# Expert block results are written to a DRAM table by choice number and summed at the end, instead of being added into the output block by block

## The chip, the cores and the metric

The kernel runs on one core of a Trainium2 chip, in one launch. The time is device microseconds of that core, the median of repeated runs. PE is the matrix engine (TensorE), ACT is ScalarE, DVE is VectorE, POOL is GpSimd and SP is the sync engine, which here only issues transfers. A transfer issued by SP or POOL is carried by 16 DMA engines.

## The reference

Two layers of a small model on 1,024 tokens (2 x 512) of 256 numbers. Each layer adds an attention branch and a feed-forward branch to x. The change touches the last part of the second layer, the mixture of experts:

```python
logits = x_flat @ Wr.T
top_logits, top_idx = jax.lax.top_k(logits, TOP_K)          # TOP_K = 2 of 8 experts
probs = jax.nn.softmax(top_logits, axis=-1)
cw = jnp.zeros((T, NUM_EXPERTS), x_flat.dtype)
cw = cw.at[jnp.arange(T)[:, None], top_idx].add(probs)
hg = jnp.einsum('eih,th->eti', Wg, x_flat)
hu = jnp.einsum('eih,th->eti', Wu, x_flat)
y = jnp.einsum('ehi,eti->eth', Wd, jax.nn.silu(hg) * hu)
return jnp.einsum('eth,te->th', y, cw)
...
return residual + moe_out
```

## The kernel before

The program is one list, `ORDER`, that every engine walks in the same order; each engine runs the steps that are its own, in order, and waits on counters of the others. The attention stages end at about 621 us of the span. What follows is the block stage, to the end.

Each of the 1,024 tokens has two choices (experts), so there are 2,048 (token, choice) pairs. They are sorted by expert into a DRAM table `sorted_rows` of `BLOCKS` = 23 blocks of 128 rows; a block belongs to one expert, and rows that no pair fills are padding. A row (`ROW` = 258 numbers) holds the token's 256 numbers, its share (the softmax weight, column `D`) and the row number at which its result belongs (column `D + 1`). The table is first filled from a tile `blank` (zero numbers, zero share, a spare row number), long before; then step ("put", 0) scatters the rows of the first choices with 8 indirect transfers of POOL, and ("put", 1) those of the second.

For block i the steps are these:

- SP, `block_weights(i)`: reads the expert's number out of `owner_i` into a register and loads that expert's gate, up and down weights (1.5 MB) into `wb[i % 4]`. The buffer must be free, which is when the result of block i - 4 has been taken (tally `by`).
- SP, `block_rows(i)`: loads the 128 rows of the block (129 KB) into `xg[i % 4]`. The buffer is free when the transfer that carries the result of block i - 4 away has landed, since that reads its row numbers from `xg`.
- ("bx", i): PE transposes the rows, ACT rounds them (`xh`), DVE takes the rest (`xl`).
- ("bw", i, half): ACT rounds half the gate and up weights (`wh`), DVE takes the rest (`wl`).
- ("gu", i): PE multiplies by gate (half 0) and up (half 1), 12 matmuls; ACT takes the silu (`bsg`), DVE multiplies (`bhm`).
- ("ht", i): PE transposes `bhm`, ACT copies it out (`hT`).
- ("dn", i): PE multiplies by the down weights, DVE scales by the share into `ys`, and POOL adds the 128 rows of `ys` into the output in DRAM with an indirect transfer that adds (`compute_op=ALU.add`, line 2094).

The order over blocks, which decides what waits for what on each engine:

```python
for i in range(BLOCKS):
    if i + 1 < BLOCKS:
        ORDER += [("bx", i + 1), ("bw", i + 1, 0)]
    ORDER.append(("gu", i))
    if i + 1 < BLOCKS:
        ORDER.append(("bw", i + 1, 1))
    if i >= 1:
        ORDER.append(("dn", i - 1))
    ORDER.append(("ht", i))
```

So on PE the rows of block i + 1 are transposed before the products of block i, and on DVE the result of block i - 1 is scaled after both weight halves of block i + 1. The output starts as the residual, written by SP (`residual(c)`) when attention is done; the adds then run one after the other, each waiting for the one before to land (counter `s_add`). `ys` has two buffers.

Of the kernel before, what the change touches and what calls it, by code (L numbers as in the profile page):

```python
# [22 lines left out]
F32 = mybir.dt.float32  # L23
F32R = mybir.dt.float32r
BF16 = mybir.dt.bfloat16
I32 = mybir.dt.int32
# [4 lines left out]
P = 128  # L31
# [73 lines left out]
def build(nc, orders, w_pack, t_pack, c_pack, r_pack, e_pack, vec_pack, bias_pack, x_in, out):  # L105
    from contextlib import ExitStack
    ctx = ExitStack()
    with ctx:  # L108
# [6 lines left out]
        def sem(name):  # L115
            return ctx.enter_context(nc.semaphore(name))
# [84 lines left out]
        for s in range(2):  # L201
# [6 lines left out]
                        ("Osb", [CH], F32), ("mtok", [TPC, 12], BF16), ("mT", [2, CH], BF16),  # L208
                        ("route", [sum(n for _, n in ROUTE)], F32), ("blank", [ROW], F32), ("choice", [NT, 2], F32),
                        ("share", [2, NT], F32), ("hot", [2, NE, NT], F32), ("both", [NE * NT], F32),  # L210
# [6 lines left out]
                        ("wrh", [256], F32R), ("wrl", [256], F32R)], x1_at)  # L217
        pta, _ = plan([("PTa", [4, 1280], F32)], mlp_at)

        moe, o = plan([("wb0", [EW], F32), ("wb1", [EW], F32), ("xg", [NXG, ROW], F32), ("ys", [2, D], F32)], slot_at[0])  # L220
        assert o <= slot_at[0] + 32768
# [9 lines left out]
        assert o <= mlp_at + 20480  # L231
        moe.update(m)
        wb = [moe[f"wb{i}"] for i in range(NWB)]
        L1 = {**l1, **l1a, **l1b, **l1c, **pta}
        CONSTS = 16 * (len(CONST) + 2)
# [17 lines left out]
        banks = [ctx.enter_context(nc.psum_tensor(f"bank{i}", [P, CH], F32)) for i in range(8)]  # L253
        pieces = nc.dram_tensor("pieces", [4, 3, 512, CH], BF16).ap()
        sorted_rows = nc.dram_tensor("sorted_rows", [BLOCKS * P, ROW], F32).ap()

# [7 lines left out]
        s_stack = [[sem(f"stack{i}_half{j}_loaded") for j in range(2)] for i in range(2)]  # L264
        s_out = sem("residual_written")
        s_route = sem("routing_constants_loaded")
# [3 lines left out]
        s_xg = [sem(f"block_rows{i}_loaded") for i in range(NXG)]  # L270
        s_add = sem("block_added_to_output")
        dve_chain = tally("dve_chain")
# [59 lines left out]
        bht = tally("block_hidden_turned")  # L332
        by = tally("block_result")


# [198 lines left out]
        for i in range(BLOCKS):  # L534
# [7 lines left out]
            ORDER.append(("ht", i))  # L542
        ORDER.append(("dn", BLOCKS - 1))

        def spare(c, i):
# [40 lines left out]
        def _(sp):  # L586
# [27 lines left out]
            for j in range(n0, LAST_JOB["qkv0"] + 1):  # L614
# [68 lines left out]
            def residual(c):  # L683
                for pr in range(2):
                    sp.wait_ge(*dproj.upto(("wout", 2 + c, pr)))
                sp.dma_start(out[c * CH:(c + 1) * CH, :].rearrange("(t p) d -> p t d", p=P),
                             X[:, c * TPC:(c + 1) * TPC, :]).then_inc(s_out, 16)
# [679 lines left out]
        def _(dve):  # L1367
# [403 lines left out]
            for it in ORDER:  # L1771
# [135 lines left out]
                elif op == "bw":  # L1907

                    _, i, half = it
                    dve.wait_ge(*wsh.upto((i, half)))  # L1910
                    if half == 0:
                        dve.wait_ge(s_wb[i % NWB], 16 * (i // NWB + 1))
                    nc.vector.tensor_tensor(moe["wl"][:, i % 2, half], raw_half(i, half), moe["wh"][:, i % 2, half].bitcast(F32),  # L1913
                                            ALU.subtract).then_inc(*wsl.tick((i, half)))
                elif op == "gu":

                    i = it[1]
                    dve.wait_ge(*mm.upto(("gu", i, 1)))
                    dve.wait_ge(*bgate.upto(i))
                    if i >= 2:  # L1920
                        dve.wait_ge(*mm.upto(("ht", i - 2)))
                    nc.vector.tensor_tensor(moe["bhm"][:, i % 2, :], moe["bsg"][:, i % 2, :], banks[2 + i % 2][:], ALU.mult)\  # L1922
                        .then_inc(*bhid.tick(i))
                elif op == "dn":

                    i = it[1]
                    dve.wait_ge(*mm.upto(("dn", i)))
                    if i >= 2:
                        dve.wait_ge(s_add, 16 * (i - 1))
                    nc.vector.tensor_scalar(moe["ys"][:, i % 2, :], banks[5 + 2 * (i % 2)][:, 0:D],  # L1930
                                            moe["xg"][:, i % NXG, D:D + 1], None, ALU.mult).then_inc(*by.tick(i))


        @block.gpsimd
        def _(pool):
# [73 lines left out]
            for it in ORDER:  # L2009
# [32 lines left out]
                elif op == "ones":  # L2042

                    if it[1] == 0:
                        pool.wait_ge(*y.upto(SWS[-1]))
                        for a in range(2):
                            nc.gpsimd.memset(L1[f"Va{a}"][:, :, :, HD:HD + 1], 1.0).then_inc(*ones_set.tick("v" if a else "v0"))
                        pool.wait_ge(*ones_set.upto("v"))
                        nc.gpsimd.memset(L1["blank"][:, 0:D + 1], 0.0).then_inc(*blank_set.tick("zero"))
                        nc.gpsimd.iota(L1["blank"][:, D + 1:D + 2].bitcast(I32), [[0, 1]], base=NT * P, channel_multiplier=1)\  # L2050
                            .then_inc(*blank_set.tick("rows"))
# [23 lines left out]
                elif op == "put":  # L2075
# [3 lines left out]
                    pool.wait_ge(*share_set.upto(j))  # L2079
                    pool.wait_ge(s_blank, 16)  # L2080
                    for g in range(NT):
# [16 lines left out]

# [91 lines left out]
```

## Time and profile before

| | |
|---|---|
| median of 3 runs (826.84 to 829.37) | 828.6 us |
| the profiled execution | 826.01 us |
| its span, first to last instruction | 824.2 us |
| mean granted TensorE clock | 0.882 of full |
| PE busy | 612.5 us (74%) |
| DVE busy | 533.1 us (65%) |
| ACT busy | 319.6 us (39%) |
| POOL busy | 276.2 us (34%) |
| the block stage, from its first row transposes (621.6 us) to the end | 202.6 us |

Busy shares are averages over stages with different limits. The block stage is a quarter of the span, and there what is read is not who is busy but who waits for whom in one round of the loop. A clock of 1.00 is 2.4 GHz, 0.50 is 1.2 GHz; TensorE gets only these two, and a share between them is a mean over time.

### The profile page before, as it was taken

The numbers are of one execution on the slowest core, as the hardware profiler recorded it, in microseconds if no ns is written. First come the engines' busy times: TensorE is split into PE (matmuls) and PEld (weight loads), VectorE is DVE, ScalarE is ACT, GpSimd is POOL, SyncE is SP. The second block draws the span as 40 slices with busy tenths as digits, with TensorE's granted clock in tenths as the row PEclk, the third lists the DMA queues.
The fourth block names the chain that finished last, engine by engine and source line by source line (L and its number), as shares of the span: only waits on it lengthen the run. The fifth ranks groups of instructions, "written<-read, shape, count | busy, mean of one in ns | idle before, by whom it ended". The sixth has DMA issues, their size and how long they took to land. (4 is left out here: it accounts for less than half of the span.)

```text
span 824.2 us, 10815 instructions
## 1 busy us (share of the span) xinstructions
PE 612.5 (74%) x3698; PEld 431.1 (52%) x3698; DVE 533.1 (65%) x1109; ACT 319.6 (39%) x581; POOL 276.2 (34%) x240
## 2 busy tenths in 40 slices
PE   3922578787768699966799888887878676767675
PEld 3711346455526578863455544543436565655554
DVE  6779988888687666838688687776317343533532
ACT  1476433222102223532366455453356333433432
POOL 3147477545466433647500100102500121121122
PEclk9965889997679999995599999998989999898988
DMA  6111100000112004499856435000382676666672
GB/s 183 39 41 49 61 1 1 0 1 0 27 48 72 5 1 120 121 172 246 123 69 83 62 55 73 8 3 27 112 284 74 194 233 198 206 222 199 201 239 25
DMA packets 43141, 79.86 MB, mean 97 GB/s; under 512 B 4624, under 2 KB 35408, under 8 KB 40144
## 3 DMA queue, kind: packets, MB, share of 16 engines
q1 hardware_dynamic: 39008, 74.05, 34.5%
q0 software_dynamic: 4080, 5.13, 3.9%
q8 instruction: 30, 0.49, 0.3%
q14 instruction: 23, 0.19, 0.1%
HBM read 63.46 MB, written 15.51 MB: 96 GB/s over the span
## 5 line engine op out<-in xcount | busy, mean ns | idle before, releaser
L1662 DVE TENSOR_REDUCE small<-bank 128x1 f32<-128x256 f32 (+3 forms) x256 | 107.6, 482 | 12.6 <-PE bank L922 11.6
L1913 DVE TENSOR_TENSOR wl<-wb,wh 128x1024 fp32r<-128x1024 f32 x46 | 56.1, 1222 | 91.6 <-ACT wh L1349 91.6
L2094 POOL DMA_INDIRECT out<-ys,xg x23 | 35.6, 1549 | 186.9 <-DVE ys L1930 173.9
L1349 ACT CAST wh<-wb 128x1024 fp32r<-128x1024 f32 x46 | 47.8, 1042 | 78.3 <-DMA wb<-e_pack 78.3
L920 PE MATMUL bank<-Ks,Qs 96*128 96x256 bf16 (+3 forms) x256 | 67.5, 331 | 5.3 <-DVE small L1662 3.7
L1974 POOL TENSOR_TENSOR al<-hm,ah 128x512 fp32r<-128x512 f32 (+1 forms) x28 | 40.9, 1462 | 90.6 <-ACT ah L1201 90.6
L947 PE MATMUL bank<-Qs,Ks 99*128 99x512 bf16 (+3 forms) x256 | 61.3, 316 | 9.4 <-issue 5.9
L1238 ACT ACTIVATE PTa<-bank 128x512 f32<-128x512 f32 (+1 forms) x96 | 44.0, 529 | 35.7 <-PE bank L949 31.2
L1238 ACT ACTIVATE PTb<-bank 128x512 f32<-128x512 f32 (+1 forms) x96 | 44.0, 530 | 32.5 <-PE bank L949 24.7
L922 PE MATMUL bank<-maskb,identb 128*128 128x128 bf16 x256 | 55.8, 237 | 0.0
L1533 DVE TENSOR_TENSOR_SCAN S<-AT,U 128x512 f32<-128x512 f32 x32 | 50.2, 1567 | 8.2 <-POOL QS L1992 7.9
L947 PEld LDWEIGHTS bank<-Qs,Ks 99*128 99x128 bf16 x256 | 25.9, 101 | 53.9 <-issue 34.2
L717 PE MATMUL bank<-ident,bhm 128*128 128x128 f32 x92 | 17.7, 324 | 48.3 <-DVE bhm L1922 48.3
L1992 POOL TENSOR_TENSOR QS<-QT,S 128x512 f32<-128x512 f32 x32 | 45.6, 1433 | 10.6 <-DVE S L1533 10.6
L949 PE MATMUL bank<-identb,maskb 128*128 128x128 bf16 x256 | 48.9, 228 | 0.0
L723 PE MATMUL bank<-XTh,wgu 128*128 128x512 f32 x64 | 33.2, 519 | 18.9 <-DVE hm L1487 18.9
L873 PE MATMUL bank<-QS,selt 128*128 128x512 f32 x64 | 41.5, 739 | 5.5 <-POOL QS L1992 4.9
L723 PE MATMUL bank<-wh,xh 128*128 128x512 f32 x92 | 44.3, 481 | 1.3 <-issue 1.3
L1201 ACT CAST ah<-hm 128x512 fp32r<-128x512 f32 (+1 forms) x28 | 17.3, 618 | 71.1 <-DVE hm L1487 71.1
L2074 POOL TENSOR_TENSOR X<-X,XA 128x1024 f32<-128x1024 f32 x2 | 4.7, 2371 | 118.8 <-DVE XA L1702 118.8
L723 PE MATMUL bank<-wb,hT 128*128 128x256 f32 x184 | 43.6, 379 | 0.7 <-ACT hT L1363 0.7
L723 PE MATMUL bank<-wh,xl 128*128 128x512 f32 x92 | 41.2, 448 | 0.0
(327 smaller groups left out, 1681.6 us busy)
## 6 DMA issues: line engine op xcount, KB each, us to landing
wb<-e_pack SPq DMA_DIRECT2D x23, 1536.0 KB, 6.6
pieces<-P SPq DMA_DIRECT2D x12, 512.0 KB, 9.9
Qs<-pieces SPq DMA_DIRECT2D x48, 128.0 KB, 5.4
Ks<-pieces SPq DMA_DIRECT2D x48, 128.0 KB, 6.0
stg<-w_pack SPq DMA_DIRECT2D x18, 256.0 KB, 2.7
wf<-t_pack SPq DMA_DIRECT2D x12, 256.0 KB, 2.7
sorted_rows<-blank SPq DMA_DIRECT2D x1, 2967.0 KB, 12.7
xg<-sorted_rows SPq DMA_DIRECT2D x23, 129.0 KB, 2.0
```

What stands on the lines that cost most here:

```text
L723: last = nc.tensor.matmul(outap, a, b_, start=start and i == 0, stop=stop and i == n - 1, **kw)
L873: nc.tensor.matmul(banks[2][:], L0["selt"][:, o:o + P], L0["QS"][:, i % 2, :], start=dd == 0, stop=dd == 7).then_inc(*red.tick(i))
L920: nc.tensor.matmul(banks[b][:, o:o + w], Q[0:96, h, i * P:(i + 1) * P], K[0:96, h, 0:w], start=True, stop=False)
L922: last = nc.tensor.matmul(banks[b][:, o + w - P:o + w], identb[:], maskb[:], start=False, stop=True)
L947: nc.tensor.matmul(banks[b][:, o:o + w], K[0:99, h, j * P:(j + 1) * P], Q[0:99, h, j * P:CH], start=True, stop=False)
L949: last = nc.tensor.matmul(banks[b][:, o:o + P], maskb[:], identb[:], start=False, stop=True)
L1238: nc.scalar.activation(pt[:, g % 4, lo_:lo_ + w], banks[b][:, 0:w], ACT.Exp).then_inc(*ex.tick((g, i_)))
L1349: nc.scalar.copy(moe["wh"][:, i % 2, half], raw_half(i, half)).then_inc(*wsh.tick((i, half)))
L1533: nc.vector.tensor_tensor_scan(L0["S"][:, i % 2, :], L0["AT"][:, c * CH:(c + 1) * CH], L0["U"][:, i % 3, :], 0.0, ALU.mult, ALU.add).then_ ...
L1662: last = nc.vector.tensor_reduce(mxv[:, i, h:h + 1], banks[b][:, o:o + w], AX.X, ALU.max, negate=True)
L1913: nc.vector.tensor_tensor(moe["wl"][:, i % 2, half], raw_half(i, half), moe["wh"][:, i % 2, half].bitcast(F32), ALU.subtract).then_inc(*ws ...
L1992: nc.gpsimd.tensor_tensor(L0["QS"][:, i % 2, :], L0["QT"][:, c * CH:(c + 1) * CH], L0["S"][:, i % 2, :], ALU.mult).then_inc(*qs.tick(i))
```

## The change

The results no longer meet in the output. A new DRAM table `results` has one row for each (token, choice) pair (2,048) and one for each of the 2,944 rows of `sorted_rows` as spare places for padding. A block's result is scattered there with a plain indirect write. At the end SP reads the first 2,048 rows back into `yt`, DVE adds first and second choices to the residual, which has stayed in `X`, and SP writes the output. With that:

- `ys` has 4 buffers and each buffer its own counter (`s_res`), so the writes don't wait for each other;
- in SP's program `block_weights(i)` now comes ahead of `block_rows(i)`, and `residual` is gone;
- the row number of a second choice is its token's plus 1,024, set by POOL between the two puts;
- each padding row has its own spare number, so the fill of `sorted_rows` is two transfers: 256 numbers a row, and the last two of each row.

```diff
@@ SP @@
-                    sp.wait_ge(s_add, 16 * (i - NXG + 1))
+                    sp.wait_ge(s_res[i % NXG], 16 * (i // NXG))
...
-            for i in range(2):
+            for i in range(NWB - 1):
                 block_weights(i)
                 block_rows(i)
-            block_weights(2)
-            block_rows(2)
-            block_rows(3)
-            residual(0)
-            block_weights(3)
-            residual(1)
-            for i in range(NXG, BLOCKS):
+            block_rows(NXG - 1)
+            block_weights(NWB - 1)
+            for i in range(NWB, BLOCKS):
+                block_weights(i)
                 block_rows(i)
-                block_weights(i)
-            sp.wait_ge(s_out, 2 * 16)
-            sp.wait_ge(s_add, BLOCKS * 16)
+            for i in range(NXG):
+                sp.wait_ge(s_res[i], 16 * ((BLOCKS - 1 - i) // NXG + 1))
+            for h in range(NT // 2):
+                for j in range(2):
+                    r0 = (j * NT + 2 * h) * P
+                    sp.dma_start(moe["yt"][:, j, 2 * h:2 * h + 2, :], results[r0:r0 + 2 * P, :].rearrange("(t p) d -> p t d", p=P))\
+                        .then_inc(s_yt[h], 16)
+            for h in range(NT // 2):
+                sp.wait_ge(*summed.upto(h))
+                c, t0 = h // 2, h % 2 * 2 * P
+                sp.dma_start(out[c, t0:t0 + 2 * P, :].rearrange("(t p) d -> p t d", p=P), X[:, 2 * h:2 * h + 2, :])\
+                    .then_inc(s_out, 16)
+            sp.wait_ge(s_out, 16 * (NT // 2))
@@ SP, the fill @@
-            sp.dma_start(sorted_rows.rearrange("(b p) d -> p b d", p=P),
-                         L1["blank"][:].unsqueeze(1).broadcast_to([P, BLOCKS, ROW])).then_inc(s_blank, 16)
+            by_block = sorted_rows.rearrange("(b p) d -> p b d", p=P)
+            sp.dma_start(by_block[:, :, 0:D], L1["blank"][:].unsqueeze(1).broadcast_to([P, BLOCKS, D])).then_inc(s_blank, 16)
+            sp.dma_start(by_block[:, :, D:ROW], L1["spare"][:]).then_inc(s_blank, 16)
@@ DVE, step dn and the new step sum @@
-                    if i >= 2:
-                        dve.wait_ge(s_add, 16 * (i - 1))
-                    nc.vector.tensor_scalar(moe["ys"][:, i % 2, :], banks[5 + 2 * (i % 2)][:, 0:D],
+                    if i >= NXG:
+                        dve.wait_ge(s_res[i % NXG], 16 * (i // NXG))
+                    nc.vector.tensor_scalar(moe["ys"][:, i % NXG, :], banks[5 + 2 * (i % 2)][:, 0:D],
...
+                elif op == "sum":
...
+                    dve.wait_ge(s_yt[h], 32)
+                    link(nc.vector.tensor_tensor(x, x, moe["yt"][:, 0, 2 * h:2 * h + 2, :], ALU.add))
+                    nc.vector.tensor_tensor(x, x, moe["yt"][:, 1, 2 * h:2 * h + 2, :], ALU.add).then_inc(*summed.tick(h))
@@ POOL, steps put and dn @@
+                    if j == 1:
+                        pool.wait_ge(s_put[0], 16 * NT)
+                        nc.gpsimd.iota(rows[:, :, D + 1].bitcast(I32), [[P, NT]], base=NT * P, channel_multiplier=1)\
+                            .then_inc(*blank_set.tick("second"))
+                        pool.wait_ge(*blank_set.upto("second"))
...
-                    if i == 0:
-                        pool.wait_ge(s_out, 2 * 16)
-                    else:
-                        pool.wait_ge(s_add, 16 * i)
                     pool.wait_ge(s_xg[i % NXG], 16 * (i // NXG + 1))
                     nc.gpsimd.indirect_dma_start(
-                        out, bass.IndirectOffsetOnAxis(ap=moe["xg"][:, i % NXG, D + 1:D + 2].bitcast(U32), axis=0),
-                        moe["ys"][:, i % 2, :], None, bounds_check=(NT + 1) * P - 1, oob_is_err=True,
-                        compute_op=ALU.add).then_inc(s_add, 16)
+                        results, bass.IndirectOffsetOnAxis(ap=moe["xg"][:, i % NXG, D + 1:D + 2].bitcast(U32), axis=0),
+                        moe["ys"][:, i % NXG, :], None, bounds_check=(2 * NT + BLOCKS) * P - 1, oob_is_err=True).then_inc(s_res[i % NXG], 16)
```

SP's program at the start of the steady part (blocks 4 and 5), before. `TENSOR_LOAD owner_i` fills the register with the expert, the `ISA` rows compute the address with it, and the names in brackets are the counters that a row waits for.

```order
L681 DMA xg<-sorted_rows 128x258 [waits block_added_to_output]
L671 TENSOR_LOAD owner_i [waits block_result]
L671 ISA x2
L672 ISA
L672 DMA wb_162<-e_pack 128x3072
L681 DMA xg<-sorted_rows 128x258 [waits block_added_to_output]
L671 TENSOR_LOAD owner_i [waits block_result]
L671 ISA x2
L672 ISA
L672 DMA wb_163<-e_pack 128x3072
```

The same place after:

```order
L679 TENSOR_LOAD owner_i [waits block_result]
L679 ISA x2
L680 ISA
L680 DMA wb_163<-e_pack 128x3072
L689 DMA xg<-sorted_rows 128x258 [waits block_result0_put]
L679 TENSOR_LOAD owner_i [waits block_result]
L679 ISA x2
L680 ISA
L680 DMA wb_164<-e_pack 128x3072
L689 DMA xg<-sorted_rows 128x258 [waits block_result1_put]
```

The load of the rows of a block, which stood ahead of the load of its weights, now stands behind it, and the wait for the landed result stands with it.

The end of SP's program after (before, it ended with the loads of block 22 and one wait for the last add):

```order
L680 DMA wb_166<-e_pack 128x3072
L689 DMA xg<-sorted_rows 128x258 [waits block_result2_put]
L704 DMA yt<-results 128x2x256 [waits block_result2_put,block_result3_put,block_result1_put,block_result0_put]
L704 DMA yt<-results 128x2x256 x7
L709 DMA out<-X 128x2x256 [waits output_summed] x4
L108 UNCONDITIONAL_BRANCH [waits output_written]
```

Eight loads and four stores are new there, and all of them stand behind the landing of the last result.

## Rows read from the trace of the kernel before

**Rows 1.** Waits of SP, 640 to 800 us: total, times, longest

```profile
SPq L681 <- DMA out<-ys,xg: 131.5, 18, 8.0
```

**Rows 2.** Timeline of SP's queue in the block stage: start, us

```profile
640.17 0.35 SPq L672 DMA_DIRECT2D wb<-e_pack  x1
...
665.31 0.32 SPq L681 DMA_DIRECT2D xg<-sorted_rows  x1
666.38 0.35 SPq L672 DMA_DIRECT2D wb<-e_pack  x1
674.09 0.32 SPq L681 DMA_DIRECT2D xg<-sorted_rows  x1
...
798.02 0.35 SPq L672 DMA_DIRECT2D wb<-e_pack  x1
```

**Rows 3.** Timeline of ACT, DVE and POOL, one round: start, us

```profile
664.35 1.04 ACT L1349 CAST wh<-wb 128x1024 fp32r<-128x1024 f32 x1 [4.50 <-DMA wb<-e_pack]
...
668.31 0.48 DVE L1930 TENSOR_SCALAR ys<-bank,xg 128x256 f32<-128x256 f32 x1
...
669.57 1.54 POOL L2094 DMA_INDIRECT out<-ys,xg  x1 [7.16 <-DVE ys L1930]
...
681.75 1.04 ACT L1349 CAST wh<-wb 128x1024 fp32r<-128x1024 f32 x1 [4.44 <-DMA wb<-e_pack]
```

**Rows 4.** Timeline of DVE and PE with the weights at hand

```profile
633.96 0.48 DVE L1930 TENSOR_SCALAR ys<-bank,xg 128x256 f32<-128x256 f32 x1
...
634.18 0.38 PE L987 MATMUL bank<-ident,xg 128*128 128x128 f32 x2
...
637.20 1.89 PE L723 MATMUL bank<-wb,hT 128*128 128x256 f32 x8
...
639.14 0.47 DVE L1930 TENSOR_SCALAR ys<-bank,xg 128x256 f32<-128x256 f32 x1
```

**Rows 5.** Windows: stretch, its us, busy PE PEld DVE ACT POOL, clock, DMA share, GB/s

```profile
663.70:681.10 17.40, 12.38 (x53) 9.95 (x52) 7.55 (x10) 6.67 (x10) 3.09 (x2) 0.90 0.68 212
```

**Rows 6.** Landing times: weights; rows issued ahead of them, 637 to 800 us

```profile
wb<-e_pack SPq DMA_DIRECT2D x23, 1536.0 KB, 6.6
...
DMA to landing us min/median/max: 2.0/2.1/7.1
```

**Rows 7.** Timeline of PE after a wait: row transposes, down products

```profile
668.13 0.63 PE L987 MATMUL bank<-ident,xg 128*128 128x128 f32 x2
...
672.41 1.89 PE L723 MATMUL bank<-wb,hT 128*128 128x256 f32 x8
```

**Rows 8.** Landing of block 1's rows, issued at 603.51, 0.39 us after its weights

```profile
DMA to landing us min/median/max: 6.5/6.5/6.5
```

**Rows 9.** Landing times of the adds, 632 to 817 us

```profile
DMA to landing us min/median/max: 3.7/4.4/7.1
```

**Rows 10.** Landing of 512 KB of residual written alone; a 128x512 addition

```profile
DMA to landing us min/median/max: 2.9/2.9/2.9
...
621.79 0.69 DVE L1702 TENSOR_TENSOR X<-bank,X 128x512 f32<-128x512 f32 x1 [0.75 <-PE bank L723]
```

**Rows 11.** The fill of sorted_rows: issue, landing; SP's next transfers

```profile
321.46 0.38 SPq L619 DMA_DIRECT2D sorted_rows<-blank  x1
...
sorted_rows<-blank SPq DMA_DIRECT2D x1, 2967.0 KB, 12.7
...
344.13 2.00 SPq L625 DMA_DIRECT2D pieces<-P  x3
```

**Rows 12.** Timeline of DVE and POOL at the end; landing of the last add

```profile
808.22 0.48 DVE L1930 TENSOR_SCALAR ys<-bank,xg 128x256 f32<-128x256 f32 x1
...
815.55 0.48 DVE L1930 TENSOR_SCALAR ys<-bank,xg 128x256 f32<-128x256 f32 x1 [2.62 <-PE bank L723]
...
818.56 1.54 POOL L2094 DMA_INDIRECT out<-ys,xg  x1 [3.04 <-issue]
...
DMA to landing us min/median/max: 3.7/3.7/3.7
```

More of the change, by code:

```diff
@@ L208, in build @@
                         ("Osb", [CH], F32), ("mtok", [TPC, 12], BF16), ("mT", [2, CH], BF16),
-                        ("route", [sum(n for _, n in ROUTE)], F32), ("blank", [ROW], F32), ("choice", [NT, 2], F32),
+                        ("route", [sum(n for _, n in ROUTE)], F32), ("blank", [D], F32), ("choice", [NT, 2], F32),
                         ("share", [2, NT], F32), ("hot", [2, NE, NT], F32), ("both", [NE * NT], F32),
@@ L217, in build @@
                         ("wrh", [256], F32R), ("wrl", [256], F32R)], x1_at)
-        pta, _ = plan([("PTa", [4, 1280], F32)], mlp_at)
-        moe, o = plan([("wb0", [EW], F32), ("wb1", [EW], F32), ("xg", [NXG, ROW], F32), ("ys", [2, D], F32)], slot_at[0])
+        pta, o = plan([("PTa", [4, 1280], F32)], mlp_at)
+        l1d, _ = plan([("spare", [BLOCKS, 2], F32)], o)
+        moe, o = plan([("wb0", [EW], F32), ("wb1", [EW], F32), ("xg", [NXG, ROW], F32)], slot_at[0])
         assert o <= slot_at[0] + 32768
@@ L232, in build @@
         moe.update(m)
+        m, _ = plan([("yt", [2, NT, D], F32), ("ys", [NXG, D], F32)], region + 82944)
+        moe.update(m)
         wb = [moe[f"wb{i}"] for i in range(NWB)]
-        L1 = {**l1, **l1a, **l1b, **l1c, **pta}
+        L1 = {**l1, **l1a, **l1b, **l1c, **l1d, **pta}
         CONSTS = 16 * (len(CONST) + 2)
@@ L264, in build @@
         s_stack = [[sem(f"stack{i}_half{j}_loaded") for j in range(2)] for i in range(2)]
-        s_out = sem("residual_written")
+        s_out = sem("output_written")
         s_route = sem("routing_constants_loaded")
@@ L270, in build @@
         s_xg = [sem(f"block_rows{i}_loaded") for i in range(NXG)]
-        s_add = sem("block_added_to_output")
+        s_res = [sem(f"block_result{i}_put") for i in range(NXG)]
+        s_yt = [sem(f"results{i}_loaded") for i in range(NT // 2)]
         dve_chain = tally("dve_chain")
@@ L333, in build @@
         by = tally("block_result")
+        summed = tally("output_summed")
         units = [("ff", c) for c in range(NC)] + [("sw", c) for c in range(NC)]
@@ L543, in build @@
         ORDER.append(("dn", BLOCKS - 1))
+        ORDER += [("sum", h) for h in range(NT // 2)]
         def spare(c, i):
@@ L681, in block_rows @@
                 sp.dma_start(moe["xg"][:, i % NXG, :], sorted_rows[i * P:(i + 1) * P, :]).then_inc(s_xg[i % NXG], 16)
[L683 to L687, printed above, removed]
-            for i in range(2):
+            for i in range(NWB - 1):
                 block_weights(i)
                 block_rows(i)
-            block_weights(2)
-            block_rows(2)
-            block_rows(3)
-            residual(0)
-            block_weights(3)
-            residual(1)
-            for i in range(NXG, BLOCKS):
-                block_rows(i)
-                block_weights(i)
-            sp.wait_ge(s_out, 2 * 16)
-            sp.wait_ge(s_add, BLOCKS * 16)
+            block_rows(NXG - 1)
+            block_weights(NWB - 1)
+            for i in range(NWB, BLOCKS):
+                block_weights(i)
+                block_rows(i)
+            for i in range(NXG):
[11 more added lines that the diff above has]
+            sp.wait_ge(s_out, 16 * (NT // 2))
         @block.tensor
@@ L1927, in _ @@
                     dve.wait_ge(*mm.upto(("dn", i)))
-                    if i >= 2:
-                        dve.wait_ge(s_add, 16 * (i - 1))
-                    nc.vector.tensor_scalar(moe["ys"][:, i % 2, :], banks[5 + 2 * (i % 2)][:, 0:D],
+                    if i >= NXG:
+                        dve.wait_ge(s_res[i % NXG], 16 * (i // NXG))
+                    nc.vector.tensor_scalar(moe["ys"][:, i % NXG, :], banks[5 + 2 * (i % 2)][:, 0:D],
                                             moe["xg"][:, i % NXG, D:D + 1], None, ALU.mult).then_inc(*by.tick(i))
+                elif op == "sum":
+                    h = it[1]
+                    x = X[:, 2 * h:2 * h + 2, :]
+                    for pr in range(2):
+                        dve.wait_ge(*dproj.upto(("wout", 2 + h // 2, pr)))
+                    dve.wait_ge(s_yt[h], 32)
+                    link(nc.vector.tensor_tensor(x, x, moe["yt"][:, 0, 2 * h:2 * h + 2, :], ALU.add))
+                    nc.vector.tensor_tensor(x, x, moe["yt"][:, 1, 2 * h:2 * h + 2, :], ALU.add).then_inc(*summed.tick(h))
         @block.gpsimd
@@ L2048, in _ @@
                         pool.wait_ge(*ones_set.upto("v"))
-                        nc.gpsimd.memset(L1["blank"][:, 0:D + 1], 0.0).then_inc(*blank_set.tick("zero"))
-                        nc.gpsimd.iota(L1["blank"][:, D + 1:D + 2].bitcast(I32), [[0, 1]], base=NT * P, channel_multiplier=1)\
+                        nc.gpsimd.memset(L1["blank"][:], 0.0).then_inc(*blank_set.tick("zero"))
+                        nc.gpsimd.memset(L1["spare"][:], 0.0).then_inc(*blank_set.tick("shares"))
+                        pool.wait_ge(*blank_set.upto("shares"))
+                        nc.gpsimd.iota(L1["spare"][:, :, 1].bitcast(I32), [[P, BLOCKS]], base=2 * NT * P, channel_multiplier=1)\
                             .then_inc(*blank_set.tick("rows"))
@@ L2180, in program @@
                 for k, v in arrays.items()}
-        o = nc.dram_tensor("out", [(NT + 1) * P, D], F32, kind="ExternalOutput").ap()
+        o = nc.dram_tensor("out", [NC, CH, D], F32, kind="ExternalOutput").ap()
         build(nc, orders, out=o, **args)
@@ L2188 @@
     r = _run(nc, [arrays], core_ids=[0])
-    return r.results[0]["out"][:NT * P].reshape(NC, CH, D)
+    return r.results[0]["out"]
```

3 lines of the change are left out of this document (2 added, 1 removed).

## The prediction

> **What bounds the kernel now.** The change lies in the block stage, so the waits of that stage come first. SP waits there in nearly every block for the last add into the output to land, 131.5 us over 18 blocks [rows 1]. A wait of SP costs nothing by itself; the timeline of its queue says what stands behind it. In every round the load of a block's rows goes out, and the load of weights 1.07 us later (665.31, 666.38), because both stand in one program and the rows' load comes first [rows 2]. So the weights, whose own buffer has long been free, wait for an add too.
>
> The timelines of the other engines close the ring [rows 3]. Block numbers: the weights that land at 664.35 are block k's. ACT begins to round them at that moment, after 4.50 us idle; DVE, which takes both halves in turn, comes to the result of block k-2 at 668.31 and ends it at 668.79, 4.44 us after the landing; POOL starts its add at 669.57 (0.78); SP is released at 674.09 (4.52), issues the weights of block k+2 1.07 us on, and they land 6.6 us later, at 681.75. Sum 17.4 us for two blocks, 8.7 for one. Over the whole stage it is the same: from the first weights held back (640.17) to the last (798.02) there are 18 blocks in 157.9 us, 8.77 each [rows 2]. It is a chain of latencies, no engine: with weights at hand a block takes 5.18 us (633.96 to 639.14), PE running through [rows 4]; in the steady stage PE works 12.4 of 17.4 us and the DMA engines 0.68 of the time [rows 5].
>
> **What the change takes from this ring.** The weights now stand ahead of the rows and wait only for DVE's result of block j-4 (`by`). The landing of the result, POOL's start and the wait for the add leave their path. From the end of a result to the issue of weights stay the register load and address, 0.75 us (end of the rows' issue at 665.63 to 666.38). The ring through the weights alone would be 0.75 + 6.6 + 4.44 = 11.8 us for two blocks, 5.9 a block.
>
> **What it puts in.** The rows of block j are now issued behind its weights, and PE needs them early: in the written order ("bx", j) stands ahead of ("gu", j-1), ("dn", j-2) and ("ht", j-1) on PE. Before, they were issued ahead of the weights and landed in 2.1 us (median), when PE came for them half a microsecond later: issued 665.31, used 668.13 [rows 2, 6, 7]. The one row of before in which a block's rows were issued right behind its weights is block 1's: 6.5 us to land, to 610.0, where its weights, issued 0.39 us earlier, have about the median 6.6 us, to 609.7 [rows 6, 8]. So rows behind weights land 0.3 us after them. Nothing else binds first: the rows are issued when the result of block j-4 has landed, 0.78 + 3.7 to 4.4 us after `by`, alone they would land 2.1 us later, at 6.6 to 7.3; behind the weights it is 0.75 + 6.6 + 0.3 = 7.65 us after `by` [rows 3, 6, 9].
>
> From there PE must transpose the rows, run the 12 products of block j-1 and then the down products of j-2, before DVE can scale j-2: in the undisturbed stretch 634.18 to 639.61, 5.43 us [rows 4]. The ring through the rows is 7.65 + 0.1 + 5.43 = 13.2 us for two blocks, 6.6 a block. It is longer than the one through the weights, so of the 2.8 us a block that the weights free, 0.7 are lost to the rows.
>
> The Trainium skill, "DMA: Bandwidth & Descriptors", section on queues, rings and completion order, says that on each DMA engine descriptors are consumed in ring order; block 1's rows agree. Without that rule the sum would go by 5.9 a block, with it by 6.6.
>
> **The clock.** PE now waits inside the ring. After a wait of before the stretch from row transposes to down products took 4.28 us (668.13 to 672.41) against 3.02 (634.18 to 637.20) [rows 4, 7]: part of it ran at 1.2 GHz, and cost 1.26 us. That happened after about 3.5 us idle a block; now 6.6 - 5.2 = 1.4 us a block stay idle. Bounds: never, 6.6 a block; in every ring, (13.2 + 1.26)/2 = 7.2. I take half of the rings, **6.9 us a block**.
>
> **Other edits.** The plain write may land sooner or later than the add; the add's rows, 3.7 to 7.1 us [rows 9], are the nearest and bound it; below 5 us it is hidden under the weights. The DMA engines have 0.68 x 8.7 = 5.9 us of work a block, the adds included [rows 5], so at 6.9 they are 86% busy and the landing times may stretch a little; at 5.9 they would be full. The dropped residual writes (512 KB each) land in 2.9 us, under attention and block 0 [rows 10]. The new `iota` and the wait between the puts lie where DVE already had to wait for the first puts; block 0's rows were there before 612 and needed at 621.6, so nothing. Splitting the fill adds a transfer of 2,944 pieces of 8 bytes. From below it costs nothing; from above as long as the first fill, 12.7 us: 321.5 + 25.4 = 346.9 against the next large transfers at 344.1, 2.8 us of overlap [rows 11]. I take nothing.
>
> The same page, section Specifications, says that below 512 B the DMA engine reads, changes and writes. By that rule the small fill would be dear for its bytes; it gives no time, and no row of before shows such a fill, so the 2.8 us stay in the range.
>
> **The tail.** Before: end of the last result 816.03, end of the span 824.2, 8.2 us; the last add is issued at 818.56, lands 3.7 later at 822.3, and 1.9 us remain [rows 12]. After, from the end of the last result: POOL 0.78 and landing 3.7, 4.5; then 2 MB back from DRAM. By size, 129 KB in 2.1 us and 1,536 KB in 6.6 give 3.2 us for 1,000 KB, so 8.2 us [rows 6]. The last two additions at 0.69 and waits, 1.6. The last 256 KB out, between 2.1 and 2.9 (rows of 129 KB, residual of 512 KB), with its issue 2.6 [rows 6, 10]. Then 1.9 again. Sum 18.8, **19 us**, 10.8 more than before. No work is left that could hide it.
>
> **Sum.** Result 0 ends at 634.44, block 4's weights go out at 635.2 and result 2 ends 13.2 us after result 0, at 647.6. Results 2 to 20: 18 x 6.9 = 124.2, to 771.8. From result 20 to 22 no weights are awaited: 808.70 to 816.03, 7.3 us, so 779.1. Tail 19: span 798.1, against 824.2. Around the span lay 1.8 us (826.0), so 799.9 for this execution. The median of runs was 2.6 above the profiled one, as far as the runs lie apart; I add half: **801 us**.
>
> **Rivals.**
> - *The rows don't hold PE up* (they overtake, or PE's order leaves room): the ring through the weights, 5.9 a block. 646.2 + 18 x 5.9 + 7.3 + 19 = 778.7, so 782 us. For it: rows are small and usually land in 2.1 us. Against: block 1's. 0.14.
> - *Results land late.* The plain write takes more than 5 us; then rows are issued so late that they come after the weights: ring 0.78 + L + 2.1 + 0.1 + 5.43. With L = 7.1, the longest add, 15.5 for two, 7.75 a block: 649.9 + 139.5 + 7.3 + 19 = 815.7, 819 us. For it: more is in flight at once. Against: the adds met weights in flight as well and took 4.4. 0.17, mostly below 815.
> - *Slower than before.* The same wait, from L = 8.1 on: the period is then 8.3 a block, what the ring gives back no longer pays the tail of 10.8. With L = 9: 8.7 a block, 651.9 + 156.6 + 7.3 + 19 = 834.8, 838 us. No add took 8 us. 0.03.
> - *Nothing measurable changes*, the ring just long enough to pay the tail: 0.02.
> - The forecast, 6.5 to 7.3 a block, 794 to 808 us: 0.64.
>
> **How the numbers follow.** The likeliest gives 801. The range takes in the rows' rival from 783 on and the late landings up to 816; what is left out is about 0.1 to 0.2. The likeliest one's own range is 794 to 808. A difference under 0.3% (2.5 us) can't be told from none here. Faster 0.95, same 0.02, slower 0.03.
>
> **What would show it.** In the profile after: weights issued 0.8 us after DVE's result four blocks earlier, 6.6 to 7.2 us apart on average; PE, not ACT, waiting in the ring, at the row transposes (L987's successor) for the transfer of the rows; rows landing with the weights, 3 us or more after their issue instead of 2.1; SP's wait for a landed result still there but costing nothing; DMA share near 0.85; a tail of 19 us after the last result, 8 of it loads of `yt`. The prediction is wrong if ACT still waits for weights and PE never for rows (then 5.9 a block), if SP's wait for a result ends later than 5 us after the write's start (then the late rival), or if the tail is far from 19.

## The result: slightly slower, and the profile after

| | before | after |
|---|---|---|
| median of 12 runs | 828.38 us (825.9 to 832.74) | 834.87 us (830.64 to 837.2) |
| ratio after to before | | 1.0072, 95% interval 1.0052 to 1.0093 |
| span of the profiled execution | 824.2 us | 833.4 us |
| mean granted TensorE clock | 0.882 | 0.858 |

The prediction was 801 us. The kernel became 0.7% slower, 6.5 us by the medians; the two profiled executions, from which all rows come, lie 9.2 us apart. Where some runs of a kernel lie over 1.5% above its fastest, its ratio to the kernel before leaves them out, while its median holds them.

Who waits in the block stage now, 640 to 800 us of the changed kernel (total, times, longest):

```profile
DVE xl L1914 <- ACT xh L1348: 59.0, 18, 5.9
...
PE bank L996 <- DMA xg<-sorted_rows: 42.9, 9, 5.0
```

and of SP's queue in the same stretch:

```profile
SPq L679 <- DVE ys L1939: 68.6, 9, 8.4
SPq L689 <- DMA results<-ys,xg: 66.0, 10, 6.8
```

ACT no longer waits for weights. PE waits for the rows (L996 is the transposes of `xg`), 9 times in 18 blocks and about 5 us each; and SP waits 66 us for a landed result, which was forecast to cost nothing. The timeline of SP's queue, which answers to [rows 2]:

```profile
662.03 0.33 SPq L689 DMA_DIRECT2D xg<-sorted_rows  x1
663.11 0.34 SPq L680 DMA_DIRECT2D wb<-e_pack  x1
663.50 0.43 SPq L689 DMA_DIRECT2D xg<-sorted_rows  x1
672.62 0.34 SPq L680 DMA_DIRECT2D wb<-e_pack  x1
679.62 0.33 SPq L689 DMA_DIRECT2D xg<-sorted_rows  x1
680.71 0.34 SPq L680 DMA_DIRECT2D wb<-e_pack  x1
681.09 0.43 SPq L689 DMA_DIRECT2D xg<-sorted_rows  x1
```

Between weights (672.62) and the rows of the same block (679.62) lie 7.0 us, and the next weights stand behind those rows, at 680.71. Blocks now come in pairs, 17.6 us for two here (662.03 to 679.62). POOL's writes of the results show the pairs too, and where the period is read: result 4 and result 20 (16 blocks).

```profile
672.66 0.97 POOL L2115 DMA_INDIRECT results<-ys,xg  x1 [11.48 <-DVE ys L1939]
677.83 0.97 POOL L2115 DMA_INDIRECT results<-ys,xg  x1 [4.20 <-DVE ys L1939]
690.05 0.97 POOL L2115 DMA_INDIRECT results<-ys,xg  x1 [11.25 <-DVE ys L1939]
...
809.50 0.97 POOL L2115 DMA_INDIRECT results<-ys,xg  x1 [11.12 <-DVE ys L1939]
```

(809.50 - 672.66)/16 = 8.55 us a block; before, weights went out 8.77 us apart. The landing times say why. First the write of 672.66, then that of 677.83, then the rows of 679.62; the fourth line is the weights of 689.99, the fifth the write of 817.56, the last of all:

```profile
DMA to landing us min/median/max: 6.9/6.9/6.9
...
DMA to landing us min/median/max: 2.6/2.6/2.6
...
DMA to landing us min/median/max: 2.1/2.1/2.1
...
DMA to landing us min/median/max: 7.0/7.0/7.0
...
DMA to landing us min/median/max: 2.4/2.4/2.4
```

The last write, with no weights in flight, takes 2.4 us. The write of 672.66 goes out beside 1.5 MB of weights, issued 0.04 us earlier, and takes 6.9. The trace has no landing for these weights, but it has one for the next pair: the weights of 689.99 land after 7.0 us, at 697.0, and the write of 690.05 beside them lands after 6.9, at 696.9. The write of 677.83 starts 5.2 us behind its weights, near their end, and takes 2.6. PE then, and DVE, after the wait (compare [rows 4, 7]):

```profile
681.76 0.69 PE L996 MATMUL bank<-ident,xg 128*128 128x128 f32 x2 [4.80 <-DMA xg<-sorted_rows]
...
686.85 1.89 PE L732 MATMUL bank<-wb,hT 128*128 128x256 f32 x8
...
688.79 0.48 DVE L1939 TENSOR_SCALAR ys<-bank,xg 128x256 f32<-128x256 f32 x1
```

From row transposes to down products it is 5.09 us, against 3.02 with the weights at hand and 4.28 after a wait of before: the granted clock was 0.50 from 681.76 to 686.10, that is 1.2 GHz for 4.3 of the 5.09 us. The window over one pair (second line; busy PE, PEld, DVE, ACT, POOL, clock, DMA share, GB/s) has the clock at 0.80, where [rows 5] has 0.90:

```profile
681.76:686.10 4.34, 4.34 (x12) 3.47 (x13) 1.65 (x2) 2.38 (x4) 0.00 (x0) 0.50 0.94 348
...
679.62:696.96 17.34, 12.59 (x52) 10.31 (x52) 7.67 (x10) 6.68 (x10) 1.94 (x2) 0.80 0.62 213
```

So the ring of the changed kernel is: result ends 671.88, write starts 672.66 (0.78), lands 679.56 (6.9), rows issued 679.62 (0.06), used 681.76 (2.14), result two blocks on ends 689.27 (7.51). Sum 17.4 us for two blocks, 8.7 a block, by chance the length of the ring that it replaced [rows 3].

The end of the changed kernel, which answers to [rows 12]: last result, its write, first and last addition, SP's transfers.

```profile
816.30 0.48 DVE L1939 TENSOR_SCALAR ys<-bank,xg 128x256 f32<-128x256 f32 x1 [2.62 <-PE bank L732]
...
817.56 0.97 POOL L2115 DMA_INDIRECT results<-ys,xg  x1 [2.13 <-DVE ys L1939]
...
823.81 0.69 DVE L1948 TENSOR_TENSOR X<-X,yt 128x512 f32<-128x512 f32 x1 [7.03 <-DMA yt<-results]
...
830.11 0.69 DVE L1949 TENSOR_TENSOR X<-X,yt 128x512 f32<-128x512 f32 x1
...
820.11 3.98 SPq L704 DMA_DIRECT2D yt<-results  x8
```

From the end of the last result (816.78) to the end of the span (833.4) it is 16.6 us, against 8.2 before. The last result itself ends only 0.75 us later than before (816.03). The whole difference of the spans, 9.2 us, is 0.75 from the stage and 8.4 from the tail. The 0.75 hides two parts: result 0 ended 1.7 us later (636.15 against 634.44) and result 4 was about 3 us later, and the slightly shorter period (8.55 us against 8.74 from add 4 to add 20 of before) made up for most of it.

### The profile page after: what moved, and what is told of

Read it like the earlier page. It is cut to its first block, busy times and chain, and to the rows that moved or that the text cites. A ratio compares the mean times of both kernels' runs of the same rounds, so it can differ in the third digit from the quotient of the medians.

```text
span 833.4 us, 10838 instructions
## 1 busy us (share of the span) xinstructions
PE 616.4 (74%) x3698; PEld 437.4 (52%) x3698; DVE 539.9 (65%) x1117; ACT 319.8 (38%) x581; POOL 262.5 (31%) x242
## 4 chain that ended last, share of the span: by engine, by line
PE 28%; DMA 13%; DVE 12%; issue 4%; ACT 2%; POOL 1%; another core or an unknown queue 0%; SPq 0%; POOLq 0%; DVEq 0%; ACTq 0%
PE bank L732 11%; DMA results<-ys,xg 9%; DVE small L1671 4%; PE bank L979 4%; PE bank L956 3%; PE bank L929 3%; DMA xg<-sorted_rows 2%; PE bank L726 2%; DMA pieces<-P 2%; PE bank L931 1%; PE bank L958 1%; DVE wl L1922 1%; PE bank L996 1%; POOL P L2087 1%; DVE mtok L1682 1%
## 5 line engine op out<-in xcount | busy, mean ns | idle before, releaser
L2115 POOL DMA_INDIRECT results<-ys,xg x23 | 22.3, 971 | 199.7 <-DVE ys L1939 187.4
L1914 DVE TENSOR_TENSOR xl<-bank,xh 128x256 fp32r<-128x256 f32 x23 | 9.8, 425 | 66.1 <-ACT xh L1348 66.1
L732 PE MATMUL bank<-XTh,wgu 128*128 128x512 f32 x64 | 36.1, 564 | 17.8 <-DVE hm L1496 17.8
L732 PE MATMUL bank<-wh,xh 128*128 128x512 f32 x92 | 46.9, 510 | 1.3 <-issue 1.3
L996 PE MATMUL bank<-ident,xg 128*128 128x128 f32 x46 | 11.1, 330 | 48.6 <-DMA xg<-sorted_rows 47.5
L732 PE MATMUL bank<-wh,xl 128*128 128x512 f32 x92 | 43.9, 477 | 0.0
## 6 DMA issues: line engine op xcount, KB each, us to landing
sorted_rows<-blank SPq DMA_DIRECT2D x1, 2944.0 KB, 13.6
```

The source lines that it names most:

```text
L732: last = nc.tensor.matmul(outap, a, b_, start=start and i == 0, stop=stop and i == n - 1, **kw)
```

## The experiments

The two theories. **Late landing:** a result that goes out beside a load of weights lands when that load is through; the rows' buffer waits for it, and SP's next weights stand behind the rows. **Order:** that rows stand behind weights, and so land with them, is the whole cause. Ratios are to the kernel before, in runs on the same chip; the period is (write of result 20 - write of result 4)/16 in the profile. e9, e10 and e11 ran on another chip than e1 to e8, so they are compared with the others by their ratios.

| run | median us | ratio (95%) | period us |
|---|---|---|---|
| changed kernel | 834.87 | 1.0072 (1.0052 to 1.0093) | 8.55 |
| e1_rows_first | 826.73 | 0.9965 (0.9944 to 0.9986) | 8.26 |
| e2_rows_ahead | 794.62 | 0.9597 (0.9552 to 0.9641) | 6.17 |
| e3_rows_behind | 806.74 | 0.9750 (0.9695 to 0.9806) | 7.02 |
| e4_add_rows_ahead | 779.08 | 0.9399 (0.9366 to 0.9433) | 6.14 |
| e5_smaller_weights | 822.42 | 0.9934 (0.9893 to 0.9975) | 7.88 |
| e6_five_buffers | 808.25 | 0.9790 (0.9740 to 0.9839) | 7.29 |
| e7_order_alone | 828.64 | 1.0010 (0.9983 to 1.0037) | 8.70 |
| e8_no_sum | 787.33 | none given | 6.11 |
| e9_busy_pe | 860.87 | 1.0385 (1.0344 to 1.0426) | 9.85 |
| e10_two_results | 799.34 | 0.9495 (0.9428 to 0.9563) | not used |
| e11_busy_pe_short | 820.55 | 0.9926 (0.9907 to 0.9945) | 7.84 |

**Rows first** (changed kernel, SP's order as before):

```diff
             for i in range(NWB, BLOCKS):
-                block_weights(i)
                 block_rows(i)
+                block_weights(i)
```

> The changed kernel with one part undone: from block 4 on SP issues a block's rows ahead of its weights again. Late landing (a result written beside a load of weights lands when that load is through; the rows' buffer and SP's program then hold the next weights): no gain, since weights wait for a landed result again, as in the kernel before. Ring 0.78 + landing + 1.07 + 6.6 + 4.44 with a landing of 3.5 to 4.4 us (the weights in flight were issued 3 us earlier): 16.4 to 17.3 us for two blocks, 8.2 to 8.65 a block, 826 to 834 us. Order (what eats the gain is only that rows stand behind weights and PE waits for them): with rows first the stall is gone, 5.9 to 6.6 a block, 785 to 800 us.

Measured 826.7 us, as late landing has it; order is out as the whole cause. With rows first weights go out at 699.90 and the write 3.7 us later, at 703.64. In this kernel the write landed in (first row; median of 650 to 760 us in the second)

```profile
DMA to landing us min/median/max: 3.1/3.1/3.1
...
DMA to landing us min/median/max: 2.8/3.4/4.6
```

703.64 + 3.1 = 706.7, and its weights landed 6.3 us after 699.90, at 706.2. The longest landing of the second line, 4.6 us, belongs to the write of 720.08: its weights, issued at 716.27, took 8.0 us, to 724.3, and it landed at 724.7. In both the write ends 0.4 to 0.5 us behind the weights, whatever its own start.

**Rows behind, seven buffers** (changed kernel, only the wait for a landed result taken away):

```diff
-NXG = 4
+NXG = 7
...
-            block_rows(NXG - 1)
+            block_rows(NWB - 1)
```

> The changed kernel with 7 buffers for rows and SP's order as it is there: weights of block i, then rows of block i. Only the wait for a landed result is taken away, the rows still land with the weights. Late landing: the ring is the one of the prediction, 0.75 + 6.6 + 0.3 + 0.1 + 5.43, and up to 2.1 more where TensorE runs at 1.2 GHz: 6.6 to 7.6 a block, 797 to 815 us. Order (rows behind weights are the whole cause): nothing changes, 8.7 a block, 831 to 836 us.

Measured 806.7 us, 7.02 a block: the ring that the prediction had drawn, once nobody waits for the results. They still land late here, 7.0 us in the median, and SP's queue waits for nothing else than DVE's result; PE waits for the rows, which land with the weights.

```profile
SPq L679 <- DVE ys L1939: 89.8, 16, 9.0
...
PE bank L996 <- DMA xg<-sorted_rows: 23.2, 15, 3.0
...
DMA to landing us min/median/max: 6.8/7.0/8.3
```

**Five buffers** (as above, with `NXG = 5`):

> The changed kernel with 5 instead of 4 buffers for rows, SP's order as it is there. Late landing: the rows of block i then wait for the result of block i - 5, one period earlier, which has landed by then; one buffer gives the whole of what seven gave: 6.6 to 7.3 a block, 800 to 812 us. If something else four blocks back holds the ring (weights buffers, result buffers): it stays with 8.7 a block, 830 to 836 us.

808.3 us: one buffer more gives nearly all that three more give.

**Rows a block ahead, seven buffers** (changed kernel):

```diff
-NXG = 4
+NXG = 7
...
-            block_rows(NXG - 1)
+            for i in range(NWB - 1, NWB + 1):
+                block_rows(i)
             block_weights(NWB - 1)
             for i in range(NWB, BLOCKS):
                 block_weights(i)
-                block_rows(i)
+                if i + 1 < BLOCKS:
+                    block_rows(i + 1)
```

> The changed kernel with 7 instead of 4 buffers for rows, and in SP's program the rows of block i + 1 right behind the weights of block i, so that rows wait only for the result of six blocks earlier. Late landing: a result may take 6.9 us and nobody waits for it; the ring through the weights is left, 0.75 + 6.6 + 4.44 us for two blocks, 5.9 a block, up to 6.5 if the DMA engines fill up: 785 to 797 us, ACT waiting for weights and PE not for rows. DMA engines as the bound instead (weights, rows and results together more than they carry): 7.5 a block or more, 812 us or more, DMA share over 0.95.

Measured 794.6 us, 6.17 a block, with more spread than most (787.1 to 797.9; the profile is of the shortest run). The ring through the weights is what is left: ACT waits for weights, 18 times, PE for no rows, and the window of 100 us has TensorE at full clock and the DMA engines at 0.83, so they are not the bound.

```profile
ACT wh L1360 <- DMA wb<-e_pack: 31.5, 18, 2.5
...
650.00:750.00 100.00, 85.64 (x415) 68.36 (x414) 60.44 (x80) 53.39 (x80) 15.25 (x17) 1.00 0.83 295
```

**The same with the adds of the kernel before** (no table, no sum; 7 row buffers, 4 result buffers):

```diff
-NXG = 4
+NXG = 7
+NYS = 4
...
-            for i in range(NXG, BLOCKS):
-                block_rows(i)
+            for i in range(NWB, BLOCKS):
                 block_weights(i)
+                if i + 1 < BLOCKS:
+                    block_rows(i + 1)
...
-                    if i >= 2:
-                        dve.wait_ge(s_add, 16 * (i - 1))
+                    if i >= NYS:
+                        dve.wait_ge(s_add, 16 * (i - NYS + 1))
...
```

> The kernel before (results added into the output, no table, no sum at the end) with 7 buffers for rows, 4 for results, and SP's order of weights of block i, then rows of block i + 1. The adds still run one after the other. Late landing: an add issued beside weights lands with them, up to 7 us, and the next one waits for it on POOL, so the adds themselves become the ring if they take over 6 us: 7.3 to 7.7 a block, 800 to 810 us; with landings of 4.4 us as before, the weights' ring of 5.9 to 6.5 a block, 776 to 790 us. Order: 5.9 to 6.5 as well. Both say faster than the kernel before, by at least 2%.

Measured 779.1 us, 6.0% faster than the kernel before, and the fastest of all. The adds land in 5.3 us (median) and just keep up with a period of 6.1; POOL waits for a landed add in nearly every block (17 times in 18), ACT for weights in every one (29.5 us), and the DMA engines are at 0.93, so which of them sets the period is not shown. The first of the two expected outcomes, an add of up to 7 us as the new ring, did not come.

```profile
POOL out L2098 <- DMA out<-ys,xg: 77.1, 17, 7.5
...
DMA to landing us min/median/max: 4.8/5.3/6.6
```

**Smaller weights** (changed kernel, the load cut from 1,536 to 1,024 KB from block 4 on):

```diff
+                n = EW if i < NWB else 2 * KC * EI
-                sp.dma_start(wb[i % NWB][:], e_pack[bass.ds(e0, P), :]).then_inc(s_wb[i % NWB], 16)
+                sp.dma_start(wb[i % NWB][:, 0:n], e_pack[bass.ds(e0, P), 0:n]).then_inc(s_wb[i % NWB], 16)
```

> The changed kernel with the weights' load cut to the gate and up weights, 1,024 instead of 1,536 KB, from block 4 on; the down weights are then those that stand in the buffer, so the results of these blocks are not the reference's. Everything else, the result's write of 128 KB too, is as it was. Late landing (the write lands when the weights issued beside it are through): weights land in about 5.0 us, so the write in 5.3 instead of 6.9, and the ring 0.78 + landing + 0.07 + 2.1 + 7.5 becomes 15.8 us for two blocks, 7.9 a block: 816 to 824 us. If the write's landing is its own matter (scattered rows of DRAM): it stays at 6.9 and the time at 831 to 837 us.

Measured 822.4 us, 7.88 a block. The write itself is untouched, and one that starts 0.3 us ahead of its weights (701.14) now lands in

```profile
DMA to landing us min/median/max: 5.9/5.9/5.9
```

The trace has no landing for these weights. The next such pair has both: weights of 718.26 took 5.2 us, to 723.5, and the write of 718.32 took 5.5, to 723.8. The write's time follows the size of the transfer beside it. 5.9 is more than the 5.3 expected and less than 6.9.

**The order alone** (kernel before, adds, four buffers):

```diff
             for i in range(NXG, BLOCKS):
-                block_rows(i)
                 block_weights(i)
+                block_rows(i)
```

> The kernel before with one part of the change alone: from block 4 on SP issues a block's weights ahead of its rows. Results are added into the output as before. Late landing: the add goes out beside the weights and lands with them or up to 1 us later, 7 to 7.7 instead of 4.4 us: 0.78 + 7.0 to 7.7 + 0.07 + 2.1 + 7.5, 17.5 to 18.2 us for two blocks, 8.7 to 9.1 a block, 828 to 836 us, no gain from weights that go out earlier. If a landing beside weights took no longer than 4.4 us: 14.9 for two, 7.4 a block, 803 to 809 us.

828.6 us, no difference, though weights may go out earlier: the adds now take 7.6 us in the median instead of 4.4 [rows 9]. What the weights gain the result gives back.

```profile
DMA to landing us min/median/max: 7.2/7.6/8.1
```

**PE kept busy** (changed kernel; matmuls of the identity ahead of the wait for rows in every second block):

```diff
+                claim(6, bxl, i)
+                if i >= NXG and i % 2 == 0:
+                    for _k in range(42):
+                        nc.tensor.matmul(banks[6][:, D:D + P], ident[:], ident[:], start=True, stop=True,
+                                         skip_group_check=True)
                 pe.wait_ge(s_xg[i % NXG], 16 * (i // NXG + 1))
-                claim(6, bxl, i)
```

> The changed kernel with 42 matmuls of the identity by itself (128x128, to unused columns of a bank, results never read) on PE ahead of its wait for rows, in every second block from block 4 on, where it waits about 5 us; they take about 4.5 us. They do nothing but keep TensorE at work. If the clock at 1.2 GHz after the wait is part of the ring, as the profile has it (5.09 us from row transposes to down products against 3.02 at full clock): the ring of 17.4 us for two blocks falls by 2.1, 7.65 a block, 815 to 822 us. If the late landing alone sets the period and the slow stretch is hidden: 831 to 837 us, or more where the extra matmuls get in the way.

(`claim` is the wait for a free bank, which must now come first.) A miss of design: each matmul takes 0.23 us, so 42 took 9.4 us and outlasted the wait, 860.9 us. With 18:

> As the run with 42 extra matmuls ahead of PE's wait for rows, but 18: there 42 took 9.4 us, 0.23 us each, so that they outlasted the wait of 5 us by 4 to 5 us; 18 take 4.1 us and end before the rows land. If the clock at 1.2 GHz is part of the ring: 17.4 us for two blocks fall by 2.1, 7.65 a block, 815 to 822 us, and the stretch from row transposes to down products takes 3.0 us instead of 5.1. If the late landing alone sets the period: 831 to 837 us with the stretch at 3.0 us.

Measured 820.6 us, 7.84 a block. The extra matmuls end about when the rows arrive, and the stretch from row transposes to down products is 3.06 us again (691.99 to 695.05), with the granted clock at 1.00. The profile lists each extra matmul as two rows:

```profile
687.97 4.18 PE L996 MATMUL bank<-ident 128*128 128x128 f32 x36
691.99 0.43 PE L1000 MATMUL bank<-ident,xg 128*128 128x128 f32 x2
695.05 1.89 PE L732 MATMUL bank<-wb,hT 128*128 128x256 f32 x8
...
691.99:695.05 3.06, 3.06 (x16) 2.53 (x15) 1.65 (x2) 2.52 (x4) 0.00 (x0) 1.00 0.93 273
```

Work that does nothing, some 4.1 us in every pair of blocks, made the kernel faster: by 12 us if the ratios 1.0072 and 0.9926 are compared, by 14 us if the medians are. The clock was part of the ring.

**No sum** (e2_rows_ahead without the reading back and the additions):

> The kernel with seven buffers for rows and rows a block ahead, without the sum: results are written to the table, but not read back or added; the residual alone is written to the output, so the output lacks the expert part. It prices the tail. By the terms of the prediction (2 MB back in 8.2 us, last additions 1.6): 8 to 10 us less than the kernel with the sum, 783 to 787 us where that had 794.6. If most of the tail is landing and the end of the program: under 4 us less.

The runs lay between 774.7 and 801.9 us, so the median of 787.3 prices nothing. The profiled executions of the two kernels, each the shortest of its runs, do: from the start of the last write to the end 7.4 us here (765.37 to 772.8), 16.0 with the sum (769.28 to 785.3). The sum costs 8.6 us.

**Two result buffers** (e4_add_rows_ahead with `NXG = 6`, `NYS = 2`):

> The kernel before with 6 buffers for rows, its 2 for results, and SP's order of weights of block i, then rows of block i + 1; results are added into the output. It asks which of the added buffers the fast version with 7 and 4 (779 us) needs. If the rows' buffers are what frees the weights: a result buffer is free again one period after it must be, so 776 to 786 us as with 4. If the results' buffers matter too, since an add beside weights lands late: DVE waits for a landed add, 7 a block or more, 795 us or more.

Faster than the kernel before. The ratio rests on the two shorter runs, 782.9 and 790.1 us; the others took 808.6 and 813.1, so the four reach into both expectations. The profile is of the run of 808.6 us. From 720 to 785 us DVE waits there for a landed add, 8 times, and a block takes 8.5 us and more; from 650 to 710 us that wait does not show:

```profile
DVE ys L1934 <- DMA out<-ys,xg: 35.6, 8, 5.9
```

So two result buffers can hold the ring in that run. Whether that is what sets the long runs apart was not shown, and with it stays open whether the adds' version needs four.

## Why the prediction was wrong

**What bounds the kernel before: right.** e2 and e4 confirm that the block stage was a chain of latencies: with the waits for results out of the weights' path a block takes 6.1 to 6.2 us, near the 5.9 of the ring through the weights.

**The step that failed** is the one in "What it puts in" that set the rows' landing: "Nothing else binds first: the rows are issued when the result of block j-4 has landed, 0.78 + 3.7 to 4.4 us after `by`". The 3.7 to 4.4 were read from adds that started 3.2 us behind their weights (666.38 and 669.57) [rows 2, 3], or with none in flight. The change itself moves the weights to the moment of the write: both are released by the same result. Then the write takes 6.9 us (in every second block), and the rows go out 7.7 us after `by`, where 4.5 to 5.2 were counted. So SP's wait for a landed result was expected as "still there but costing nothing". In its place the runs showed a landing of 6.9 us on the path of the rows and, behind them in SP's program, of the next weights; with the wait taken away the same kernel takes 806.7 us (e3), and with one buffer more 808.3 (e6).

The trace of the kernel before held the answer. The longest add of [rows 9], 7.1 us, is the one of 640.41, and it went out 0.24 us behind the weights of 640.17 [rows 2]:

```profile
640.41 1.58 POOL L2094 DMA_INDIRECT out<-ys,xg  x1 [3.54 <-DVE ys L1930]
...
DMA to landing us min/median/max: 7.1/7.1/7.1
```

It was the only add of the stage in the position that the change gives to every second write, and it was read as the far end of a spread. The add of 669.57 was a weaker hint: it landed at 674.1, 1.3 us after its weights (666.38, landed in 6.4). A landing that ends with another transfer should not have been taken as a duration of its own.

The Trainium skill, "DMA: Bandwidth & Descriptors", section on queues, rings and completion order, says that the signal by which a transfer reports its end is written only after every earlier write of the same DMA engine, across its queues. The landings of 6.9 and 3.1 us agree with that; no run here tells whether the data itself had arrived earlier. The write of 5.9 us in e5 started 0.3 us ahead of its weights, so by that sentence alone it need not have waited for them; what held it no run shows.

**The late rival had this ring** (0.17), with nearly the right landing, 7.1 us, and a point of 5 us from which it decides. It did not have the cause, that the change itself moves the weights beside the write. Its time, 819 us, was still short, because it left the clock out: it had 5.43 from rows to result, measured 7.51. Its argument against, "the adds met weights in flight as well and took 4.4", is the same error. The rival "slower than before" (0.03) came nearest, 838 us with the ring of 17.4 us, but by luck: it needs a landing of 9 us, where 6.9 and the slow clock together make up that ring.

**The clock** was mis-sized: 1.26 us in half of the rings was counted, 2.07 in every ring is what the profile has (5.09 against 3.02). e11 puts this at 12 to 14 us of the whole. The count was taken from a kernel in which the slow stretch lay off the ring, after 3.6 us idle; here PE idles 5 us in one piece, since the blocks come in pairs.

**Rows behind weights: right.** They land with them (rows of 681.09 at 688.5, weights of 680.71 at 688.2), and with nobody waiting for results (e3) the period is 7.02, forecast 6.9 for this ring. So the Trainium skill's rule of ring order ("DMA: Bandwidth & Descriptors", queues, rings and completion order) agrees. Order alone was not the cause in the changed kernel (e1).

**The tail: nearly right,** 16.6 us where 19 were counted. The landing took 2.5 instead of 3.7, the last store and the end 2.6 instead of 4.5, the loads about 9 instead of 8.2. e8's price for reading back and adding, 8.6 us, fits the 8.4 us that the tail grew.

**The fill: no cost that the trace shows.** The small fill landed in 16.6 us behind the large one (13.6), its issue held SP for 4.8 us, and SP's first pieces went out 1.1 us later than before, but attention ended no later: the last of its sums on PE started 1.2 us earlier than before (610.19 against 611.43). That result 0 came 1.7 us later goes with two stretches at a lower clock that the kernel before did not have: 0.62 over the output products (617.4 to 621.9 us) and 0.82 over the first blocks (625.0 to 633.7); whether the change causes them was not tried.

**The sum** then: the last result was forecast to end at 779.1, 36.9 us earlier than before (816.03), and ended at 816.78. The forecast ring was 13.2 us for two blocks. In the measured one the rows are used 9.9 us after the result instead of 7.75, 2.1 more for the late landing, and result follows rows after 7.5 instead of 5.4, 2.1 more for the clock: 17.4, and the tail comes on top.

## What to carry to other kernels

The time of a small transfer to land is not its own: read beside what it was in flight, and ask whether the change moves it beside something larger. A wait for a landing must then not stand in one program ahead of the loads that feed the ring; in the changed kernel one more buffer (5 for 4) took it off the ring, 808.3 us for 834.9. The extra buffers and SP's new order with the old adds gave 6.0%, where the table and the sum at the end, with the same buffers, gave 4.0%.

## What the runs showed of the hardware

- A write of 128 KB from POOL's queue landed in 2.4 us alone, in 6.9 beside 1.5 MB of weights from SP's queue (which took 7.0), in 3.1 when started 3.7 us behind them (they landed 0.5 us before it), in 5.5 to 5.9 beside 1 MB (5.2). Whether its data or only the signal of its end waits for the larger one was not tried.
- An add of the same size took 7.6 us beside weights (e7, median) and 3.7 alone [rows 12].
- After about 5 us without work TensorE ran at 1.2 GHz for 4.3 us (681.76 to 686.10, granted clock 0.50); matmuls whose results nobody reads kept it at 2.4 GHz (e11, 1.00).
